# Second layer's normalised tiles turned two at a time into both banks of one PSUM pair, with a second staging buffer and a newly ordered plan

### What does this kernel compute?

```python
def _layernorm(x, axis=-1, eps=1e-05):
    m = jnp.mean(x, axis=axis, keepdims=True)
    v = jnp.var(x, axis=axis, keepdims=True)
    return (x - m) / jnp.sqrt(v + eps)

# _L0_attn_ref: causal, 32 heads of 16, 8 groups of keys and values
# _L0_ffn_ref:  rms norm * ln_w, then down(silu(gate) * up), inner width 1792
# _L1_attn_ref: causal, 32 heads of 16, biases on q, k, v and the output
# _L1_ffn_ref:  down(silu(gate) * up), inner width 1376
x = L0_attn_x
xn = _layernorm(x, axis=-1)
x = x + _L0_attn_ref(xn, ...) + _L0_ffn_ref(xn, ...)
xn = _layernorm(x, axis=-1)
x = x + _L1_attn_ref(xn, ...) + _L1_ffn_ref(xn, ...)
return x
```

### Which lines change?

`w_ln_two` takes the place of `w_ln` in the second layer: two tiles are normalised into the two halves of `xn`, turned one behind the other into the two banks of one pair, and the pair is free when the second tile's low part is made. The wait of VectorE before it writes `xn` goes from the turn of the tile before to that of the tile two before. The planner's step times, lags and due times have new values, and `when` adds to each due time a shift, interpolated from the table `EASE`, which has a knot every two attention steps. With that the order of the steps on all engines is laid down anew. The layer 0 turns and all arithmetic stay.

```diff
-PE_US = {'xtr': 0.75, 'proj': 2.76, 'vtr': 0.982, 'v1': 1.414, 'out': 1.353, 'S': 0.25, 'T': 0.252, 'PV': 2.8, 'busy': 2.5}
+PE_US = {'xtr': 0.75, 'proj': 2.76, 'vtr': 1.2, 'v1': 1.488, 'out': 1.38, 'S': 0.25, 'T': 0.244, 'PV': 2.928, 'busy': 2.5}
...
-TRANSFER = 3.865
+TRANSFER = 2.699
...
-EARLY = 3.368
-LATE = 8.865
-LOAD_AHEAD = 29.489
+EARLY = 2.995
+LATE = 8.984
+LOAD_AHEAD = 24.401
...
-O_AT = 10.925
+O_AT = 10.411
...
-VISIT_SPAN = 0.928
-T_LATER = 0.567
-PV_AT = 0.356
-BETWEEN = 2.298
-S_APART, T_APART = 1.795, 1.518
-LN_AT = (0.18, 0.32, 0.6, 0.74)
-X_AT = (12.0, 18.351)
-Q_AT = 2.206
-OCTET_AT = (13.3, 15.8, 17.8, 18.45, 21.84, 23.8, 25.8, 27.8)
+VISIT_SPAN = 0.9
+T_LATER = 1.186
+PV_AT = 0.37
+BETWEEN = 1.481
+S_APART, T_APART = 2.382, 1.5
+LN_AT = (0.31, 0.71)
+X_AT = (12.31, 18.351)
+Q_AT = 2.673
+OCTET_AT = (13.3, 15.79, 17.8, 18.45, 21.91, 24.09, 25.8, 27.85)
 SECOND_OCTET = 66.0
-HOLD = {2: 4.4, 3: 8.3}
-V_AT_STAGE = (13.98, 22.95)
+HOLD = {2: 3.8, 3: 7.8}
+V_AT_STAGE = (13.04, 22.79)
 NEAR = 0.05
+EASE_APART = 2
+EASE = (-0.38, 0.0, 0.0, 0.0, 0.0, -0.06, 0.0, -1.41, 0.0, -0.8, 0.0, 0.0, 0.0, 0.0, 0.0, 0.0, 0.0, 0.4)
...
+    def ln_two(b, first):
+        turns = []
+        for tt in (first, first + 1):
+            i = take("xn")
+            made = place("dve", max(at("stats", 1, b, "x"), after("late", i - 2)), "xn", 1, b, "x", tt, ("late", i), -1)
+            turns.append((made, i, tt))
+        n, free = take_pair("P")
+        for half, (made, i, tt) in enumerate(turns):
+            e = end["late", i] = pe_step(max(made, free), "xtr", 2 * n + half, ("late", i), 1, b, "x", tt)
+            hi = place("act", max(e, after("x_read", b)), "xhi", 2 * n + half, "x", b, tt)
+            done = place("dve", hi, "xlo", 2 * n + half, "x", b, tt)
+            fill_slot(b, 1, "x", 1, done)
+        free_pair(n, done)
+
+    def ln_two_ready(b):
+        ready = max(at("stats", 1, b, "x"), after("late", state["xn"] - 2))
+        if ready == NEVER:
+            return NEVER
+        return max(pair_free(), gap("dve", ready, DVE_US["xn"]) + DVE_US["xn"] + SIGNAL["dve"])
+
+    def w_ln_two(b):
+        w = [(0.1, lambda: at("x_final", 0, b), lambda: ln_stats(1, b))]
+        return w + [(1.0, lambda: ln_two_ready(b), lambda tt=tt: ln_two(b, tt)) for tt in range(0, TT, 2)]
...
-    for first, w in zip(X_AT, (w_ln(1, 0, "x", 0, True), w_ln(1, 1, "x", 1, True))):
-        timed += [(first, step) for step in w[:-TT]]
-        timed += [(first + at, step) for at, step in zip(LN_AT, w[-TT:])]
+    for first, w in zip(X_AT, (w_ln_two(0), w_ln_two(1))):
+        timed += [(first, w[0])]
+        timed += [(first + at, step) for at, step in zip(LN_AT, w[1:])]
...
     def when(u):
-        return begin + stage * u
+        at_knot, into = divmod(min(max(u / EASE_APART, 0.0), len(EASE) - 1.001), 1)
+        early, late = EASE[int(at_knot)], EASE[int(at_knot) + 1]
+        return begin + stage * u + early + (late - early) * into
...
-        xn = sb("xn", [P, D], F32)
+        xn = sb("xn", [P, 2, D], F32)
...
-                    n = n_xn[g]
                     dve.wait_ge(stats_done, n_stats[("newton" if l else "rstd2" if what == "n" else "rstd", l, b)])
-                    if own < 0 and n >= 2:
-                        dve.wait_ge(work_done, xtr_made[n - 1])
+                    if own < 0 and g[1] >= 2:
+                        dve.wait_ge(work_done, late_made[g[1] - 2])
                     scale = rstd if what == "x" else rstd_n
-                    dst = xn[:, :] if own < 0 else h[:, own, :]
+                    dst = xn[:, g[1] % 2, :] if own < 0 else h[:, own, :]
...
-                    src = h[:, name[1], :] if name[0] == "early" else xn[:, :]
+                    src = h[:, name[1], :] if name[0] == "early" else xn[:, name[1] % 2, :]
```

More of the change, by code:

```diff
@@ L93 @@
           "recip": 0.45, "norm": 0.75, "hlo": 0.7}
-POOL_US = {'wlo': 1.27, 'xbias': 1.125, 'mask': 0.425}
+POOL_US = {'wlo': 1.269, 'xbias': 1.25, 'mask': 0.431}
 SP_US = {"wload": 0.43, "losave": 0.4, "loback": 0.4, "qkout": 0.4, "qkin": 2.5, "kin": 2.5, "mout": 0.8, "min": 0.8,
@@ L97 @@
 US = {"pe": PE_US, "act": ACT_US, "dve": DVE_US, "pool": POOL_US, "sp": SP_US}
-SIGNAL = {"pe": 0.22, "act": 0.16, "dve": 0.15, "pool": 0.1, "sp": 0.1}
-TRANSFER = 3.865
+SIGNAL = {'pe': 0.22, 'act': 0.146, 'dve': 0.15, 'pool': 0.051, 'sp': 0.1}
+TRANSFER = 2.699
 HALF_TILE = 0.69
-QK_WRITE, QK_READ = 5.889, 8.0
-O_WRITE, O_READ = 3.872, 6.995
-R_WRITE, R_READ = 4.0, 4.847
+QK_WRITE, QK_READ = 6.809, 8.007
+O_WRITE, O_READ = 4.295, 8.373
+R_WRITE, R_READ = 4.0, 5.021
 BIAS_READ = 8.0
-BIAS_APART = 9.804
-EARLY = 3.368
-LATE = 8.865
-LOAD_AHEAD = 29.489
+BIAS_APART = 7.707
+EARLY = 2.995
+LATE = 8.984
+LOAD_AHEAD = 24.401
 TAIL = 37.724
-O_AT = 10.925
+O_AT = 10.411
 QK_AT = 0
-VISIT_SPAN = 0.928
-T_LATER = 0.567
-PV_AT = 0.356
-BETWEEN = 2.298
-S_APART, T_APART = 1.795, 1.518
-LN_AT = (0.18, 0.32, 0.6, 0.74)
-X_AT = (12.0, 18.351)
-Q_AT = 2.206
-OCTET_AT = (13.3, 15.8, 17.8, 18.45, 21.84, 23.8, 25.8, 27.8)
+VISIT_SPAN = 0.9
[7 more added lines that the diff above has]
+OCTET_AT = (13.3, 15.79, 17.8, 18.45, 21.91, 24.09, 25.8, 27.85)
 SECOND_OCTET = 66.0
-HOLD = {2: 4.4, 3: 8.3}
-V_AT_STAGE = (13.98, 22.95)
+HOLD = {2: 3.8, 3: 7.8}
+V_AT_STAGE = (13.04, 22.79)
 NEAR = 0.05
+EASE_APART = 2
+EASE = (-0.38, 0.0, 0.0, 0.0, 0.0, -0.06, 0.0, -1.41, 0.0, -0.8, 0.0, 0.0, 0.0, 0.0, 0.0, 0.0, 0.0, 0.4)
 X_LOADED = (3.5, 9.0)
@@ L881, in two_layers @@
         qk_g = {s[1]: s[2] for s in SE if s[0] == "qhi"}
-        xtr_made = {n_xn[s[2]]: n_made[s[1]] for s in PE if s[0] == "xtr"}
+        late_made = {s[2][1]: n_made[s[1]] for s in PE if s[0] == "xtr" and s[2][0] == "late"}
         x_final = {}
```

### What did one profiled run look like?

One profiled execution on the slowest core, in us unless ns is written; L12 is line 12 of the kernel. 1 busy time (PEld: TensorE's weight loads), 2 busy tenths in 40 slices (PEclk: granted clock), 3 DMA queues, 4 the chain that ended last, 5 costly groups with the idle time before them and its releaser, 6 DMA issues.

```text
span 773.4 us, 18570 instructions
## 1 busy us (share of the span) xinstructions
PE 751.3 (97%) x7030; PEld 576.4 (75%) x7030; DVE 519.6 (67%) x1546; ACT 391.4 (51%) x589; POOL 399.8 (52%) x548
## 2 busy tenths in 40 slices
PE   8999999999999999999999999999999999999997
PEld 4778878777777777677777776677787777777876
DVE  7748765678886678765686888675666787664324
ACT  3444455466654464555555545454546645544631
POOL 4434455555665554455563644455468654545541
PEclk9999999999999999999999999999999999999999
DMA  7757347373747373645858485867775766733341
GB/s 234 205 171 172 81 144 162 114 160 88 147 126 158 102 159 114 132 136 143 196 126 210 125 130 168 143 190 123 219 127 196 147 190 172 153 111 102 107 114 67
DMA packets 71784, 113.49 MB, mean 147 GB/s; under 512 B 21128, under 2 KB 21128, under 8 KB 71688
## 3 DMA queue, kind: packets, MB, share of 16 engines
q1 hardware_dynamic: 67088, 103.92, 54.9%
q10 hardware_dynamic: 4608, 8.39, 3.0%
HBM read 86.78 MB, written 25.43 MB: 145 GB/s over the span
## 4 chain that ended last, share of the span: by engine, by line
PE 86%; DMA 6%; DVE 3%; ACT 1%; SPq 1%; issue 1%; POOL 0%; DVEq 0%; POOLq 0%; ACTq 0%
PE pair L1424 66%; PE pair L1571 9%; PE pair L1555 5%; PE pair L1537 5%; DMA o_scratch<-o_t 3%; DMA k_op<-qk_scratch 1%; PE pair L1436 1%; DMA q_op<-m_scratch 1%; SPq L990 1%; DVE pair L1367 1%; PE pair L1443 1%; DMA context<-o_scratch 1%; DVE gate L1329 1%; DVE h L1338 1%; ACT gate L1144 0%
## 5 line engine op out<-in xcount | busy, mean ns | idle before, releaser
L1089 POOL TENSOR_TENSOR w_lo<-w_raw,w_hi 128x512 fp32r<-128x512 f32 x201 | 262.2, 1316 | 119.4 <-ACT w_hi L1132 113.4
L1367 DVE CUSTOM_DVE_ANT_0 pair<-pair,causal 128x128 f32<-128x128 f32 (+3 forms) x512 | 237.1, 520 | 83.9 <-PE pair L1537 83.5
L1112 POOL TENSOR_SCALAR_AFFINE_SELECT p<-p 128x256 f32<-128x256 f32 (+1 forms) x320 | 116.1, 386 | 238.8 <-ACT p L1125 238.7
L1125 ACT ACTIVATE p<-pair 128x1024 f32<-128x1024 f32 x160 | 164.1, 1026 | 123.2 <-PE pair L1555 116.5
L1424 PE MATMUL pair<-xt_hi,w_hi 64*128 64x512 f32 x1024 | 205.2, 394 | 5.0 <-DVE h L1338 3.4
L1424 PE MATMUL pair<-xt_lo,w_hi 64*128 64x512 f32 x1024 | 201.9, 388 | 0.0
L1424 PE MATMUL pair<-xt_hi,w_lo 64*128 64x512 f32 x1024 | 201.7, 387 | 0.0
L1132 ACT ACTIVATE w_hi<-w_raw 128x512 fp32r<-128x512 f32 x201 | 119.3, 627 | 33.2 <-PE pair L1424 21.7
L1424 PEld LDWEIGHTS pair<-xt_hi,w_hi 64*128 64x128 f32 x1024 | 97.8, 184 | 28.6 <-DVE h L1338 4.3
L1424 PEld LDWEIGHTS pair<-xt_hi,w_lo 64*128 64x128 f32 x1024 | 97.7, 184 | 19.8
L1424 PEld LDWEIGHTS pair<-xt_lo,w_hi 64*128 64x128 f32 x1024 | 97.9, 185 | 16.5
(11 more groups left out here) (81 smaller groups left out, 652.3 us busy)
## 6 DMA issues: line engine op xcount, KB each, us to landing
w_raw<-weights_in SPq DMA_DIRECT2D x201, 256.0 KB, 3.4
qk_scratch<-qk_parts SPq DMA_DIRECT2D x24, 512.0 KB, 3.8
q_op<-qk_scratch SPq DMA_DIRECT2D x96, 128.0 KB, 4.6
o_scratch<-o_t ACTq DMA_DIRECT2D x32, 256.0 KB, 3.6
k_op<-qk_scratch SPq DMA_DIRECT2D x48, 128.0 KB, 7.2
context<-o_scratch SPq DMA_DIRECT2D x16, 256.0 KB
inverse<-r_scratch SPq DMA_DIRECT2D x16, 256.0 KB
k_op<-k_scratch SPq DMA_DIRECT2D x48, 64.0 KB, 5.0
```

The costliest lines, as they stand in the source:

```text
L1089: pool.tensor_tensor(w_lo[:, c % SPLIT, :], w_raw[:, c % RAW, :], w_hi[:, c % SPLIT, :].bitcast(F32), ALU.subtract).then_inc(split_done, 1)
L1112: pool.affine_select(out=view, in_=view, compare_op=ALU.is_ge, fill=0.0, base=0, pattern=[[0, n], [1, P]] if n == 2 else [[1, P]], channel ...
L1125: act.activation(p32[:, j % PRING:j % PRING + 2, :], pairs[slot_of[n]][:, :, :], ACT.Exp, scale=SCALE).then_inc(exp_done, 1)
L1367: last = dve.tensor_tensor_reduce(out=bank[:, at:at + n], in0=bank[:, at:at + n], in1=causal[:, 512 - n:], scale=1.0, scalar=LOWEST, op0=A ...
```

### How fast was the old version?

| | |
|---|---|
| time, median of 3 runs | 774.65 us (773.36 to 775.68) |
| profiled execution, own time | 775.48 us |
| its span | 773.4 us |
| granted TensorE clock, mean | 0.999 |
| TensorE matmul busy | 751.3 us (97% of the span) |
| VectorE busy | 519.6 us (67%) |
| GpSimd busy | 399.8 us (52%) |
| ScalarE busy | 391.4 us (51%) |
| chain that ended last | TensorE 86%, DMA 6%, VectorE 3% |

### Faster or slower?

New time over old: 0.9939, so faster.

| | before | changed |
|---|---|---|
| time, median | 774.77 us (4 runs, 773.36 to 775.68) | 769.57 us (4 runs, 769.09 to 771.45) |
| ratio | | 0.9939, 95% interval 0.9917 to 0.9961 |
| profiled execution, own time | 775.48 us | 771.45 us |
| its span | 773.4 us | 769.4 us |
| TensorE matmul busy, and the rest of the span | 751.35 and 22.05 us | 749.17 and 20.23 us |

The changed kernel is 5.2 us faster. The execution that was profiled was the slowest of its four, so its trace shows 4.0 of the 5.2 us.

What follows compares the result with a forecast made beforehand. TensorE was taken to bound the kernel, with only its idle time open to change: 1.2 us plus 1.7 us, 2.9 us off 774.65 us, gives about 771.8 us, between 768.5 and 776.0, with chance 0.5 for faster.

Steps and rivals of the forecast that it cites:

- only its idle time around the norms would shrink: TensorE, second layer's tiles normalised and turned: idle 7.21 us in all, of which 2.9 us would go; no arithmetic step goes.
- the wait of 1.2 us for a normalised tile: TensorE, second layer's norms: one wait, counted as gone since a turn need not end before the next tile is made.
- half of the 3.4 us in which projections waited for VectorE's gate products: TensorE, second layer's norms: four waits; 1.7 us goes, as PSUM pairs are free more often and score due times move.
- the turns take nothing out of TensorE's own work: Transposes of staged tiles on TensorE: all 48 are kept, 7.8 us, so nothing comes out of that sum.
- nothing would be given back elsewhere: Outside the norms: the sum has no term for it; only the last stretch's 4.67 us idle was named, expected to stay.
- the rival that the new order only moves gaps about: Whole kernel: gaps only move, for no change in time; called nearly as likely as the gain, chance 0.33 for the same.
- The strongest way to slower: PSUM pairs held until the second tile's low part; scores and projections wait, a second set of gaps, 777.3 us; slower 0.17.

### Why was the prediction right in direction, and where its steps missed?

The main cause of the gain: while the second layer's tiles are normalised and turned, from 300 to 500 us, TensorE waits less for a late VectorE. Its waits for VectorE there fell from 6.1 to 1.8 us; new waits for key operands, 1.8 us, took a part of that back, and its idle time there fell from 7.2 to 3.7 us. Turning two tiles at a time and the new order bring that together, and neither brought the whole alone. With the changed kernel's order kept on TensorE but the tiles turned one at a time the kernel took 776.75 us instead of 769.57, with 6.0 us of waits for VectorE in 7.8 us of idle time from 300 to 500 us. With two turns and all planner times old it took 776.56 us. With two turns and only the due times of the norms new, so that dense work lies between the pairs, it took 773.46 us (ratio to before 0.9974, 0.9956 to 0.9991, where the whole change has 0.9939), so less than half of the gain comes without the rest of the new times. That VectorE is busy for less time (506.1 instead of 519.6 us) is not what gains: with single turns in the new order it was busy for 505.5 us, at 776.75 us.

- That TensorE bounds the kernel and that only its idle time around the norms would shrink, by about 2.9 us: the place was right, the "only" was not. Idle time from 300 to 500 us fell by 3.5 us, and the time came out at 769.57 us where 771.8 was predicted. That the sum came as near is partly luck. In the two traces, which show 4.0 of the 5.2 us, idle time over the whole span fell by 1.8 us and not by 2.9, and the rest came out of TensorE's busy time, 2.2 us less, which had been put at nothing.
- That the wait of 1.2 us for a normalised tile would go: it went, but the reason given, that a tile no longer waits for the turn before it to leave the one buffer, was wrong. In the kernel before, VectorE came straight from the statistics and two reductions of the maxima to that tile, and had not been waiting for the buffer: the turn before, of the last tile of batch 0, was at 334.22 us (VectorE's timeline, start and length):

```profile
462.23 0.16 DVE L1227 SCALAR_TENSOR_TENSOR rstd<-newton,rstd 128x4 f32<-128x4 f32 x1
462.31 0.69 DVE L1367 CUSTOM_DVE_ANT_0 pair<-pair,causal 128x512 f32<-128x512 f32 x1
...
462.92 0.73 DVE L1367 CUSTOM_DVE_ANT_0 pair<-pair,causal 128x512 f32<-128x512 f32 x1
...
463.57 0.54 DVE L1281 TENSOR_SCALAR xn<-x,mv,rstd 128x512 f32<-128x512 f32 x1
```

 With single turns in the new order the second buffer alone moved nothing (776.75 us without it, ratio to before 1.0034; 778.61 us with it, ratio 1.0033), and with two turns in nearly the old order, at 773.46 us, the 1.2 us wait was there again in spite of the buffer. In the changed kernel the statistics end 6.9 us ahead of the first tile, and VectorE makes both tiles of a pair back to back, ahead of TensorE. These lines of VectorE in the changed kernel's timeline show it; TensorE's turns of these tiles start at 460.93 and 469.55 us:

```profile
452.26 0.16 DVE L1255 SCALAR_TENSOR_TENSOR rstd<-newton,rstd 128x4 f32<-128x4 f32 x1
...
459.29 1.09 DVE L1308 TENSOR_SCALAR xn<-x,mv,rstd 128x512 f32<-128x512 f32 x2
...
468.01 1.03 DVE L1308 TENSOR_SCALAR xn<-x,mv,rstd 128x512 f32<-128x512 f32 x2
```

- That half of the 3.4 us in which projections waited for VectorE's gate products would go, 1.7 us: 2.2 us went, to 1.2 us. The step was somewhat small. Much of it came with the turns and not with the times, as the prediction's reason, fewer PSUM pairs taken by turns, would have it: with single turns and TensorE's order otherwise the same these waits were 2.5 us, and with two turns and only the norms' due times new 1.0 us. That free pairs are the reason is not shown by itself.
- That the turns take nothing out of TensorE's own work: missed. The 48 transposes fell from 7.8 to 7.0 us, since a turn of two tiles goes into the transposes and out again once; with single turns in the same order they were at 7.8 us again. The rows of the kernel before held a sign of it: the score visit behind a turn starts 0.91 us behind the last dense pair, where dense pairs follow each other at 0.23 us, so a single turn adds 0.68 us, where four more transposes in one turn lengthen it by 0.43 us (from 0.66 to 1.09 us); a double one in the changed kernel adds 1.15 us and not twice 0.68. The Trainium skill's page TensorEngine Tiling (Array Packing), under Key Properties, says that a change of the tiling mode drains TensorE; the trace fits this, since the transposes use 128 rows and the dense work 64, with about 0.2 us spared for each double turn; the drain itself is not seen in it.
- That nothing would be given back elsewhere, a term that the sum left out: missed. Of the 3.5 us, 0.7 us came back ahead of 300 us and 1.0 us from 500 to 740 us, where idle time rose from 3.85 to 4.81 us; so the rival that the new order only moves gaps about was true of nearly half. Waits of score visits for key operands are 2.2 us of the idle time behind 500 us, where they had been 1.3 us. They differ between profiles: with the table of shifts at zero and almost the same order, such waits over the whole span came to 1.4 us where the changed kernel's profile has 4.1 us.
- The strongest way to slower, a pair held longer and a new set of gaps at 777.3 us: it did not come in the changed kernel, where no wait for a tile's low part is listed from 300 to 500 us. With two turns and old times its size did come, 776.56 us, but not by a pair held longer: TensorE stood 2.9 us between two turns for a late tile, and its clock fell.

The account of the 4.0 us that the two traces show: idle time 1.8 us, the transposes 0.8 us. The warming matmuls at the start took 0.7 us less (9.2 and 8.5 us), but they lie between 8.2 and 9.6 us in the other runs' profiles, so this is no part of the change. The other 0.7 us of busy time is not put to a cause.

The table of shifts has no measurable part in the gain: with all its knots at zero the kernel took 770.60 us (ratio to before 0.993, 0.9909 to 0.9952). Which of the other new times matter stays open. They hang together: the due lag of the transposed scores alone put back gave 792.80 us, and the new times without double turns, ordered freely, 785.80 us.

### What carries over to other kernels?

Where one engine is 97% busy, read the gain of a change from the waits of that engine in the stretch that is touched, and see from the helper's own timeline whether it waited for a buffer or was simply busy; another buffer can cure only the first. Here, with single turns, it took VectorE's 2.8 us of waits for the buffer away, and the time stayed. Put work that a late helper must feed behind a piece of dense work, and group turns of the same kind, for the switch between shapes was paid per group (0.2 us each here). An order laid down by a planner is one piece: a part of a retuning that is taken alone can cost several times what the whole brings, so test parts with the other choices pinned.

### What did the runs show of the hardware?

The granted clock of TensorE fell behind single waits. With two turns and old times it was 0.77 from 478 to 486 us, where TensorE waited 2.93 us between two turns, and 0.61 in the 4 us behind. With two turns and only the norms' due times new it was 0.91 from 300 to 320 us, where TensorE had done value products for 2.35 us and then waited 1.86 us. There dense pairs start every 0.43 us at the lower level (1.2 GHz) and every 0.23 us at the higher (2.4 GHz), as these lines of that run's timeline show (start, length):

```profile
312.18 0.63 PE L1451 MATMUL pair<-xt_lo,w_hi 64*128 64x512 f32 x2
312.61 0.63 PE L1451 MATMUL pair<-xt_hi,w_lo 64*128 64x512 f32 x2
...
314.06 0.40 PE L1451 MATMUL pair<-xt_lo,w_hi 64*128 64x512 f32 x2
314.29 0.40 PE L1451 MATMUL pair<-xt_hi,w_lo 64*128 64x512 f32 x2
```

The same wait need not have the same end. The two kernels with single turns in the new order, with one buffer and with two, have the same order on TensorE and the same wait of 1.85 us for a tile, near 470 us, between transposed scores and a turn. With one buffer the profile keeps a clock of 1.00; with two it has 0.94, and the dense pairs behind the wait start every 0.43 us (the same stretch of both, first with one buffer):

```profile
470.00:500.00 30.00, 27.76 (x266) 19.98 (x268) 21.48 (x65) 14.85 (x23) 12.63 (x20) 1.00 0.47 96
470.00:500.00 30.00, 27.05 (x246) 18.95 (x247) 21.50 (x68) 14.23 (x22) 11.55 (x19) 0.94 0.42 93
```

So a wait of about this length may cost its own time alone, or about as much again: an estimate is that at 0.91 for 20 us the clock gave 1.8 us less than at 1.00, and at 0.94 for 30 us as much. The Trainium skill's page TensorE: Matmul & The Clock Gate, under What's actually happening, says that a gate sets the clock by how busy the array has been; these runs agree in that the clock fell behind a wait at each of the three places.

The other surprise is the size of what order alone does: the same arithmetic took from 769.57 to 792.80 us in the orders and turns tried here, 3%.
